# Cross-attention: value products of two key tiles in one group, key tiles of 128 columns, and another row order of the stacked keys

**Profile.** The page is one execution under the profiler, slowest core; times in us unless marked ns, Lnnn a source line. Parts: engine busy times, 40 slices in busy tenths (PEclk is TensorE's granted clock), DMA queues, the critical chain, the costliest instruction groups (busy, mean ns, idle before and its releaser), DMA issues. The chain is left out here.

```text
span 1139.0 us, 31858 instructions
## 1 busy us (share of the span) xinstructions
PE 1013.4 (89%) x11130; PEld 689.9 (61%) x11130; DVE 863.6 (76%) x2029; ACT 591.0 (52%) x1169; POOL 409.8 (36%) x378
## 2 busy tenths in 40 slices
PE   1523899999999999999999999999999999488998
PEld 0311566666666666666666666666666666276665
DVE  7613677777777787778787877777877873888998
ACT  1200565666666656666665656666656566254221
POOL 6311444444444444444444444444444430201000
PEclk9755899999999999999999999999999999798999
DMA  3688787888788888888887788887888870000001
GB/s 79 73 100 102 114 117 114 117 116 114 108 120 113 116 113 113 114 117 114 115 116 108 113 117 114 115 116 109 118 113 116 113 103 5 21 2 1 22 21 32
DMA packets 109582, 107.23 MB, mean 94 GB/s; under 512 B 14281, under 2 KB 108617, under 8 KB 109545
## 3 DMA queue, kind: packets, MB, share of 16 engines
q1 hardware_dynamic: 109544, 106.74, 66.9%
HBM read 28.01 MB, written 0.92 MB: 25 GB/s over the span
## 5 line engine op out<-in xcount | busy, mean ns | idle before, releaser
L443 DVE TENSOR_REDUCE max_part<-m_bank 112x1 f32<-112x500 f32 x768 | 506.8, 674 | 188.3 <-PE m_bank L683 179.1
L373 ACT ACTIVATE probs<-s_bank 125x448 f32<-125x448 f32 x768 | 375.5, 541 | 191.5 <-PE s_bank L666 189.3
L683 PE MATMUL m_bank<-k_stack,q_max 96*112 96x500 bf16 x768 | 307.8, 404 | 39.5 <-DMA k_stack<-kp 21.1
L337 POOL TENSOR_TENSOR kp<-k,kp 128x500 bf16<-128x500 f32 x96 | 109.2, 1137 | 520.5 <-ACT kp L397 440.5
L699 PE MATMUL y_sum<-probs,v_aug 125*25 125x168 f32 (+1 forms) x4608 | 255.3, 296 | 0.2 <-ACT probs L373 0.2
L666 PEld LDWEIGHTS s_bank<-q_turn,k_stack 128*125 128x125 bf16 x3072 | 225.4, 138 | 44.0 <-issue 20.4
L666 PE MATMUL s_bank<-q_turn,k_stack 128*125 128x112 bf16 x3072 | 246.4, 223 | 1.1 <-ACT q_turn L405 0.6
L699 PEld LDWEIGHTS y_sum<-probs,v_aug 125*25 125x25 f32 (+1 forms) x4608 | 136.2, 100 | 104.9 <-issue 65.5
L683 PEld LDWEIGHTS m_bank<-k_stack,q_max 96*112 96x112 bf16 x768 | 100.4, 131 | 125.5 <-issue 57.5
L393 ACT ACTIVATE k<-bank_b,bk 128x500 f32<-128x500 f32 x96 | 65.1, 678 | 204.7 <-PE bank_b L715 204.7
L715 PE MATMUL bank_b<-cT,wk 128*128 128x500 f32 x192 | 101.2, 609 | 28.7 <-DMA cT<-in_ctx 28.7
(11 more groups left out here) (173 smaller groups left out, 809.1 us busy)
## 6 DMA issues: line engine op xcount, KB each, us to landing
k_stack<-kp SPq DMA_DIRECT2D x576, 125.0 KB, 4.6
cT<-in_ctx SPq DMA_DIRECT2D x96, 250.0 KB, 5.0
q_stack<-qp SPq DMA_DIRECT2D x12, 210.0 KB
w<-in_W SPq DMA_DIRECT2D x27, 64.0 KB, 2.0
k_stack<-k_stack SPq DMA_DIRECT2D x5, 250.0 KB, 22.9
out<-x SPq DMA_DIRECT2D x8, 112.0 KB
x<-in_x SPq DMA_DIRECT2D x2, 336.0 KB
x<-in_x SPq DMA_DIRECT2D x2, 112.0 KB
```

The source lines that it names most:

```text
L337: g.tensor_tensor(kp[:, k % 3, 1, :], k32[:, k % 2, :], kp[:, k % 3, 0, :], ALU.subtract)
L373: a.activation(probs[0:TK, (NT * k + tile) % 3, HALF * half:HALF * (half + 1)], s_bank[j % 3][0:TK, 0:HALF], ACT.Exp, scale=SCALE).then_in ...
L443: v.tensor_reduce(max_part[:, kk // CPB % 2, pair, kk % CPB:kk % CPB + 1], m_bank[pair % 2][0:PQ, 0:CH], AX_X, ALU.max).then_inc(max_read, 1)
L683: pe.matmul(m_bank[pair % 2][0:PQ, 0:CH], q_max[:, kk // CPB % 2, PQ * pair:PQ * (pair + 1)], t.k_stack[0:ROWS, kk % PERIOD, pair, :], sta ...
```

**Timings so far.**

- runs: 1139.56, 1140.92, 1141.34 us
- profiled execution, span: 1139.0 us
- TensorE matmul / weight load busy: 1013.4 us (89%) / 689.9 us (61%)
- VectorE busy: 863.6 us (76%)
- ScalarE busy: 591.0 us (52%)
- GpSimd busy: 409.8 us (36%)
- DMA queue 1, share of 16 engines: 66.9%
- matmuls of `pv`, L699, x4608: 255.3 us
- matmuls of `scores`, L666, x3072: 246.4 us
- matmuls of `max_scores`, L683, x768: 307.8 us
- row maxima on VectorE, L443, x768: 506.8 us

**Task.**

```python
q = relu(layernorm(x) @ Wq + bq);  k = relu(ctx @ Wk + bk);  v = relu(ctx @ Wv + bv)   # heads of 8
attn = softmax(einsum('bhqd,bhkd->bhqk', q, k) / sqrt(8))
x = x + relu(einsum('bhqk,bhkd->bhqd', attn, v) @ Wo + bo)
x = x + ffn(layernorm(x))      # small self-attention, then 8 experts, two of them chosen per token
```

**Modification.** Four key tiles of a chunk start at columns 0, 124, 248 and 372 and are 128 columns wide. Of the first three only 124 rows are used, since the next tile has the other four again; of the last, all 128. `pv` takes two tiles at a time: eight matmuls of three heads, and then four of two heads, the second tile's on column tiles 2 and 3, so that the sums of heads 12 to 15 lie in two parts. `fold`, two unit matrices one above the other, adds the parts when the sums are transposed. `probs` has four tiles in place of three. A slot's 16 rows lie six partitions apart in the stack and no longer side by side. In TensorE's step the keys move ahead of the first `pv`, and the values to the end of the step; on VectorE the values follow the seventh row maximum.

```diff
@@ -27,8 +27,10 @@
 HP = H // 2
 PQ = 2 * SQ
 CH = 500
-TK = 125
-NT = CH // TK
+TK = 128
+NT = 4
+K_FROM = [0, 124, 248, 372]
+K_LEN = [124, 124, 124, 128]
 CPB = SK // CH
 NCH = B * CPB
 PERIOD = 2 * CPB
@@ -45,8 +47,8 @@
 EPS_LN, EPS_RMS = 1e-5, 1e-6
 
 
-GROUPS = [(0, 3, 0, 0, 0), (3, 3, 1, 0, 25), (6, 3, 2, 0, 50), (9, 3, 3, 0, 75),
-          (12, 2, 0, 3 * SQ, 100), (14, 2, 1, 3 * SQ, 117)]
+WIDE = [(0, 0, 0), (3, 1, 25), (6, 2, 50), (9, 3, 75)]
+NARROW = [(12, 0, 100), (14, 1, 117)]
 VW = 134
 YW = 5 * SQ
 OUT_COL = 128
@@ -107,7 +109,7 @@
         k32 = sb("k32", [D, 2, CH])
         k_res = sb("k_res", [D, CH])
         kp = sb("kp", [D, 3, 3, CH], BF16)
-        probs = sb("probs", [128, 3, H * SQ])
+        probs = sb("probs", [128, NT, H * SQ])
         q_max = sb("q_max", [ROWS, 2, HP * PQ], BF16)
         max_part = sb("max_part", [PQ, 2, HP, CPB])
         neg_max = sb("neg_max", [PQ, HP])
@@ -117,6 +119,7 @@
         y_rec = sb("y_rec", [SQ, H])
         yn = sb("yn", [128, D])
         ynT = sb("ynT", [D, SQ])
+        fold = sb("fold", [128, 64])
         o_tmp = sb("o_tmp", [128, D])
         x_new = sb("x_new", [128, D])
         x_stats = sb("x_stats", [128, 6])
@@ -253,7 +256,7 @@
                     wait(sp, scores_done, 2 * NT * (n - 5))
                     sp.wait_ge(kcut_ready, n + 1)
                     for s in range(NSLOT):
-                        sp.dma_start(t.k_stack[16 * s:16 * s + 16, (k + 5) % PERIOD, :, :],
+                        sp.dma_start(t.k_stack[s:ROWS:NSLOT, (k + 5) % PERIOD, :, :],
                                      kp[:, (k + 5) % 3, K_PART[s], :]).then_inc(stack_loaded[(k + 5) % PERIOD], 16)
 
 
@@ -280,8 +283,8 @@
             sp.wait_ge(q_zero, 1)
 
             def stack_q(s, h2, batches, done):
-                r = 16 * s + 8 * h2
-                sp.dma_start(t.q_stack[r:r + 8, :, h2, batches, :].rearrange("p g b q -> p g (b q)"),
+                r = 8 * NSLOT * h2
+                sp.dma_start(t.q_stack[r + s:r + 8 * NSLOT:NSLOT, :, h2, batches, :].rearrange("p g b q -> p g (b q)"),
                              qp[64 * h2:64 * h2 + 64, Q_PART[s], batches, :].rearrange("p b q -> p (b q)"))\
                     .then_inc(done, 16)
 
@@ -368,10 +371,10 @@
                 if there(n):
                     j = 2 * NT * k + 2 * tile + half
                     a.wait_ge(scores_done, 2 * NT * n + 2 * tile + half + 1)
-                    if half == 0:
-                        wait(a, pv_done, NT * n + tile - 2)
-                    a.activation(probs[0:TK, (NT * k + tile) % 3, HALF * half:HALF * (half + 1)],
-                                 s_bank[j % 3][0:TK, 0:HALF], ACT.Exp, scale=SCALE).then_inc(probs_ready, 1)
+                    if half == 0 and tile % 2 == 0:
+                        wait(a, pv_done, 2 * n + tile // 2 - 1)
+                    a.activation(probs[0:K_LEN[tile], tile, HALF * half:HALF * (half + 1)],
+                                 s_bank[j % 3][0:K_LEN[tile], 0:HALF], ACT.Exp, scale=SCALE).then_inc(probs_ready, 1)
 
             def turn_back(i, k):
                 b = 2 * i + k // 3 - 1
@@ -447,7 +450,7 @@
 
                 b = 2 * i + k // 3 - 1
                 if k % 3 == 0 and there(b, B):
-                    v.wait_ge(pv_done, NT * CPB * (b + 1))
+                    v.wait_ge(pv_done, 2 * CPB * (b + 1))
                     v.tensor_copy(y_raw[:, :], y_bank[:, 0:YW]).then_inc(y_ready, 1)
 
             def finish_b(i, k):
@@ -519,7 +522,7 @@
                 n, kk = at(i, k + 5), k + 5
                 if there(n):
                     v.wait_ge(vals_done, n + 1)
-                    wait(v, pv_done, NT * (n - 5))
+                    wait(v, pv_done, 2 * (n - 5))
                     va = t.v_aug[:, kk % PERIOD, :, :]
                     pv = bank_a[0:TK, :].rearrange("p (t c) -> p t c", t=NT)
 
@@ -544,10 +547,10 @@
                 statistics_b(i, k)
                 pair_max(i, k, 4)
                 statistics_c(i, k)
-                values(i, k)
                 pair_max(i, k, 5)
                 finish_b(i, k)
                 pair_max(i, k, 6)
+                values(i, k)
                 pair_max(i, k, 7)
 
             def parts_of_max(i, k):
@@ -583,6 +586,7 @@
             v.memset(t.mv[:, :, :], 0.0)
             v.wait_ge(ident, 1)
             v.tensor_copy(t.ident_b[:, :], t.ident[:, :])
+            v.tensor_tensor(fold[:, :], t.ident[:, 0:64], t.ident[:, 64:128], ALU.add)
 
             def statistics(r):
                 for n in range(PAIRS)[r]:
@@ -664,7 +668,7 @@
                     for p in range(4):
                         g = 4 * half + p
                         m = pe.matmul(s_bank[j % 3][0:TK, PQ * p:PQ * (p + 1)],
-                                      t.k_stack[:, k % PERIOD, g, TK * tile:TK * (tile + 1)],
+                                      t.k_stack[:, k % PERIOD, g, K_FROM[tile]:K_FROM[tile] + TK],
                                       t.q_turn[:, k // 3 % 2, PQ * g:PQ * (g + 1)], start=True, stop=True)
                     m.then_inc(scores_done, 1)
 
@@ -683,23 +687,30 @@
                 pe.matmul(m_bank[pair % 2][0:PQ, 0:CH], q_max[:, kk // CPB % 2, PQ * pair:PQ * (pair + 1)],
                           t.k_stack[0:ROWS, kk % PERIOD, pair, :], start=True, stop=True).then_inc(maxs_done, 1)
 
-            def pv(i, k, tile):
+            def pv(i, k, duo):
 
                 n = at(i, k)
                 if not there(n):
                     return
-                first, last = k % 3 == 0 and tile == 0, k % 3 == 2 and tile == NT - 1
+                first, last = k % 3 == 0 and duo == 0, k % 3 == 2 and duo == 1
                 if first:
                     wait(pe, y_ready, 2 * i + k // 3)
-                if tile == 0:
+                if duo == 0:
                     pe.wait_ge(v_ready, n + 1)
-                pe.wait_ge(probs_ready, 2 * NT * n + 2 * tile + 2)
-                for head, cnt, col_tile, col, vcol in GROUPS:
-                    wd = DK * cnt + 1
-                    m = pe.matmul(y_bank[32 * col_tile:32 * col_tile + wd, col:col + SQ * cnt],
-                                  t.v_aug[:, k % PERIOD, tile, vcol:vcol + wd],
-                                  probs[0:TK, (NT * k + tile) % 3, SQ * head:SQ * (head + cnt)],
-                                  start=first and col == 0, stop=last, skip_group_check=True)
+                pe.wait_ge(probs_ready, 2 * NT * n + 4 * duo + 4)
+                for tile in (2 * duo, 2 * duo + 1):
+                    for head, col_tile, vcol in WIDE:
+                        pe.matmul(y_bank[32 * col_tile:32 * col_tile + 25, 0:3 * SQ],
+                                  t.v_aug[0:K_LEN[tile], k % PERIOD, tile, vcol:vcol + 25],
+                                  probs[0:K_LEN[tile], tile, SQ * head:SQ * (head + 3)],
+                                  start=first and tile == 0, stop=last, skip_group_check=True)
+                for odd in range(2):
+                    tile = 2 * duo + odd
+                    for head, col_tile, vcol in NARROW:
+                        r = 32 * (2 * odd + col_tile)
+                        m = pe.matmul(y_bank[r:r + 17, 3 * SQ:5 * SQ], t.v_aug[0:K_LEN[tile], k % PERIOD, tile, vcol:vcol + 17],
+                                      probs[0:K_LEN[tile], tile, SQ * head:SQ * (head + 2)],
+                                      start=False, stop=last, skip_group_check=True)
                 m.then_inc(pv_done, 1)
 
             def keys(i, k):
@@ -719,10 +730,10 @@
                 if not there(n):
                     return
                 wait(pe, v_ready, n)
-                if k % 3 == 0:
-                    wait(pe, shift_ready, 2 * (2 * i + k // 3) + 1)
+                if k % 3 == 2:
+                    wait(pe, shift_ready, 2 * (2 * i + (k + 1) // 3) + 1)
                 for tile in range(NT):
-                    m = pe.matmul(bank_a[0:TK, D * tile:D * (tile + 1)], cT[:, kk % 3, TK * tile:TK * (tile + 1)],
+                    m = pe.matmul(bank_a[0:TK, D * tile:D * (tile + 1)], cT[:, kk % 3, K_FROM[tile]:K_FROM[tile] + TK],
                                   t.wv[:, :], start=True, stop=True)
                 m.then_inc(vals_done, 1)
 
@@ -737,7 +748,7 @@
                     pe.wait_ge(o_ready, b - 1)
                 for half, bank in enumerate((bank_a, bank_b)):
                     if half == 0:
-                        pe.wait_ge(v_ready, min_chunk(n + 6))
+                        pe.wait_ge(v_ready, min_chunk(n + 5))
                     else:
                         pe.wait_ge(k1_ready, min_chunk(n + 7))
                     for p in range(4):
@@ -757,10 +768,12 @@
                 pe.wait_ge(k1_ready, min_chunk(at(i, k + 7)))
 
                 pe.transpose(bank_b[:, 0:128], y_raw[:, 0:128], t.ident[:, :])
-                for j in range(1, 5):
-                    rows, col = (128, 128 * j) if j < 3 else (64, 3 * 128 + 64 * (j - 3))
```

(26 more changed lines are left out.)

**Predicted.** TensorE was taken to bound the kernel. Savings of 0.85 us per chunk, less 0.05 to 0.1 us, left about 0.78 us over some 92 chunks: 72 us, giving 1068 us, range 1040 to 1105 us.

**After the run.** Change in run time: -9.4%.

The changed kernel takes 1032.85 us (median of four runs, 1031.57 to 1035.34) against 1140.62 us before: a ratio of 0.9057 with a 95% interval of 0.9043 to 0.9072. It is faster by 107.8 us, beyond the lower end of the range, 1040 us. The profiled execution spans 1032.0 us.

A forecast was written before the change was run, and what follows sets the result against it.

The forecast's parts named there:

- the new row order: Stack writes six partitions apart: in the strongest case for slower they take a quarter longer, ending near 1163 us.
- the sign: Direction given for stack writes six partitions apart: slower, by a quarter, in the strongest case for slower.
- the place: Where slower stack writes would act: per chunk, the DMA's 7.35 us becoming 9.2 us and setting the pace.
- The steady forecast: Chunks at full pace: about 0.78 us saved in each of some 92, together 72 us.
- The three savings written down: TensorE's work per chunk: narrow value products, column tiling changes and score weight loads, together put at 0.85 us less.
- Narrow value products on four column tiles in place of two: Value products on TensorE: the 112-column part needed once per two tiles, 0.24 us less per duo, 0.48 us per chunk.
- Two fewer changes into and out of the column tiling: TensorE around the value product groups: two fewer changes per chunk, giving some 0.1 us each.
- The 128-column weight load: Score matmuls on TensorE: if 128 columns load faster, up to 0.34 us per chunk returns, otherwise nothing; counted 0.2 us.
- Waits for VectorE: Between TensorE and VectorE, with VectorE close to 90% busy and only two banks between: 0.05 to 0.1 us taken back.

**Why the kernel gained more than was predicted.**

**Main cause of the measured outcome.** The 107.8 us come from two places. Some 38 us come almost wholly from the start, because the stacked rows lie six partitions apart: that part of the change alone, in the kernel before, took 1102.33 us against 1140.67 us, with the steady chunk unchanged at 8.95 us. The other 69.5 us (1102.33 to 1032.85) come from TensorE's shorter work, with its new order, in the steady part, where a chunk went from 8.96 us to 8.16 us. The traces of the kernel before and the changed one split the time alike: the fifth chunk's last row maximum ends 32 us earlier (131.75 to 99.47 us), and the 91 chunks after it take 75 us less.

**The step that failed.** The prediction summed only what TensorE saves per chunk in the steady part, 0.78 us over 92 chunks, 72 us. It put the start at nothing and took the new row order only as a risk, that writes six partitions apart might make the transfers a quarter longer and the kernel 1163 us. Two things were wrong in that: the sign, and the place. Packets became quicker: in the steady part the DMA engines were busy for 0.82 of the time before and 0.47 after, with 124 GB/s in place of 114, and a 125 KB transfer into the stack landed after a median of 2.4 us in place of 4.4. And at the start the transfers were what TensorE waited for: between 34 and 120 us its matmuls waited 48.5 us for the context and the stacked keys before, 14.2 us after, and 12.1 us with the row order changed alone. Between 60 and 80 us the kernel before had TensorE busy for 3.71 of 20 us at a granted clock of 0.50 while the DMA engines were busy for 0.89 of the time and moved 102 GB/s. The page before shows it as well: in the third of the 40 slices (57 to 85 us) TensorE has a 2, the clock a 5 and DMA an 8. A sum worked out from the stretch after 300 us cannot contain it. In the changed kernel the same stretch moved 184 GB/s, and the sixth chunk's stack was issued at 90.97 us where it had been at 123.55 us.

The Trainium skill, "SBUF — State Buffer", section "Door 1: The DMA port swizzle", says that DMA bandwidth depends on how many of 16 ports the partitions reach, that partitions 0 to 15 reach four, and gives the mapping. By that mapping, an estimate, a slot's sixteen rows reach 13 or 14 when they lie six apart. The trace agrees with the direction: 102 GB/s with rows side by side and 184 GB/s with rows apart, and 195 GB/s with the row order changed alone. No run here tells the ports themselves apart.

**Which transfers.** The keys' stack alone with rows six apart gave 14.5 us of the 38 (the kernel took 1126.41 us), although its transfers carry more bytes than the queries' between 34 and 120 us (30 of 125 KB against 12 of 210 KB). The remaining 24 us came only when the queries' rows were spread as well. Three issues of queries' transfers near 61 us took the sync engine 10.72 us before, 7.63 us with the keys' rows apart, and 2.25 us with both. That these issues are the way in which the queries' rows cost the 24 us is likely but not shown, and the queries' rows alone were not tried.

**The steady forecast held in size, by luck.** It was 72 us, and the measured part is 69.5 us, but no term had the right size, and the errors cancelled. (The three savings written down make 0.88 us per chunk and not 0.85, and 72 us off 1140.92 us are 1069 us and not 1068; neither matters.)

- Narrow value products on four column tiles in place of two: forecast by columns at 0.48 us per chunk. With them put back on two column tiles a group of two tiles took 1.07 us and not 0.89, and the kernel 1057.11 us, 24.3 us more. So the term is 0.36 us per chunk, a quarter less than forecast.
- Two fewer changes into and out of the column tiling: forecast at 0.1 us each, 0.2 us per chunk. The max matmul ahead of a group still holds TensorE for 0.31 us, against 0.22 us elsewhere, and there are two such places per chunk in place of four: 0.18 us. But the group itself became shorter through the pairing too, from twice 0.60 us to 1.07 us even with the narrow products on two column tiles: another 0.26 us per chunk. Together that is 0.44 us, twice the forecast. With the narrow products on two column tiles and 125 columns both put back, the kernel took 1075.67 us; the 26.7 us from there to 1102.33 us belong to the pairing and the new order together, and the order by itself was not tried.
- The 128-column weight load: counted at 0.2 us between 0 and 0.34. Eight score matmuls went from 0.46 to 0.39 us, so 0.28 us per chunk; 125 columns put back cost 16.4 us (1049.22 us). The mean weight load of the score matmuls went from 138 to 99 ns, while the float32 one of the value projection, widened alike, went from 187 to 191 ns. The Trainium skill, "TensorE: Matmul & The Clock Gate", section "Weight-path perf modes — Fast Weight Load (FWL) and DoubleRow", says that a fast load is used for 128 weights that are not float32; the trace agrees with both halves.
- Waits for VectorE: 0.05 to 0.1 us per chunk were taken off. The three savings above make about 1.08 us per chunk (0.36, 0.44 and 0.28), and the chunk became 0.79 us shorter, so about 0.29 us went elsewhere, three to six times the forecast. That it went into waits for VectorE agrees with the trace: the waits of the weight loads for the row maxima, ahead of the max matmuls, rose from 24.7 us in 67 chunks to 44.3 us in 61, from 0.37 to 0.73 us per chunk, and those of the max matmuls themselves from 0.15 to 0.23 us. Weight loads overlap matmuls, so these waits don't give the size of the loss. This term was too small and hid that the savings were too small as well.

**The row order carries the steady gain too.** With rows side by side in the changed kernel the time was 1099.03 us, 66 us more and not 38: a chunk took 8.46 us, and TensorE waited 22.2 us in 500 us for stacked keys. So the split into 38 and 69.5 us holds for the rows first and TensorE's work second. By themselves the rows give 38.3 us and TensorE's shorter work 41.6 us, and together they give 107.8. A part that does next to nothing for the steady pace of the old kernel is needed for that of the new one.

**What to carry to other kernels.**

Sum a change over the start and the end as well as over the steady part. Here a slice of the start in which TensorE was nearly idle at the lower clock and the DMA engines were busy for 0.8 to 0.9 was bound by transfers, and making those cheaper gave 38 us that the steady chunks could not show. A change of where rows land in SBUF changed the speed of the transfers, so its sign has to be worked out or tried, and not only listed as a risk. Where one engine bound the kernel and the DMA engines stood at 0.82, shortening the first engine's work by a tenth brought the second into play: the two parts were worth 107.8 us together, and 38.3 and 41.6 us one at a time.

A total that comes out right does not show that its terms are right. Here the steady sum came within 3 us because the savings as a whole and the waits were both put too low.
